# Two of four attention heads are flipped by VectorE's 32x32 blocks and DMA, and the normalising moves to ScalarE

## The chip, the cores and the metric

One core of a Trainium2 chip runs the kernel. The metric is the device time of one execution in microseconds. The core's engines are TensorE (PE), VectorE (DVE), ScalarE (ACT), GpSimd (POOL) and SyncE (SP), which here only issues DMAs. Each works through its own instructions in order; semaphores hold them together.

## The reference

Sixteen graphs of 512 nodes with 128 features. A graph attention layer with four heads, a residual and a layernorm, then a dense masked attention, a residual and a layernorm:

```python
support = (inputs @ weight).reshape(b, n, H, D).transpose(0, 2, 1, 3)      # H = 4, D = 32
w = leaky(f1 + f2)                                                          # 512 x 512 a head
masked = jnp.einsum('bhik,bkj->bhij', w, adj)
attn = jnp.where(mask, jax.nn.softmax(jnp.where(mask, masked, -jnp.inf), axis=3), 0.0)
out = jnp.tanh(einsum(attn, support) + bias + inputs @ proj_w.T + proj_b)
x1 = _layernorm(x + out)
h = jnp.clip(scores * adj, 0.0, CLAMP_HI) - NEG_PENALTY * (1.0 - adj)       # scores = relu q . relu k
y = _layernorm(x1 + softmax(h) @ v)
```

## The kernel before

Work is staged in turns, one for each graph g, with two more at the end. Turn g computes the four heads of graph g, finishes the first layer of graph g - 1, and does the dense attention of graph g - 2. A turn has 20 slots: slots 0 to 3 hold the four 128-row tiles of the dense attention, slots 4 to 7 those of head 0, 8 to 11 of head 1, 12 to 15 of head 2, 16 to 19 of head 3. Every engine walks the slots with an order written by hand; constants say in which slot a job stands.

A head tile: TensorE makes the score (eight matmuls, L399, w as a high and a low part), VectorE finds zeros (L645) and masks (L655), ScalarE takes the exponential (L554), and three slots later (LAG_T) TensorE flips the tile by four transposes through the identity (`flip_tile`, L418) into one of two banks flip0 and flip1; ScalarE copies the flipped tile to probT (L565). Scores, masked values and probabilities have rings of four buffers (RING).

The part of graph g - 1, with the slots that matter here: `head_values` multiplies the flipped probabilities by the values on TensorE (slot VALUES = 3, L430); ScalarE copies them; `heads_job` flips them back (HEADS = 5, L439); VectorE scales them and adds the skip; ScalarE takes tanh (TANH = 6); VectorE adds the residual and makes the row statistics (RESIDUAL = 6, L704 and L711); GpSimd makes 1/std in `inverse_std` (L888, L890); VectorE normalises x1 (CENTRE = 9, L739); TensorE flips x1 and makes q, k and v (slots 14 to 18). The dense part ends with a second inverse_std and with the output's normalising on VectorE (WRITE_OUT = 16, L720).

GpSimd's order in a turn is: cap (L910), split of head 1, inverse_std for x1, split of head 2, inverse_std for the output, split of head 3, adj_r (L934), split of the next graph's head 0. A split turns w into w_hi and w_lo (L874, L881) and must be done before the head's first score. The split of head 2 also waits for the score of slot 7, that of head 3 for slot 11.

Side jobs of TensorE (f2, f1, sp0, sp1, o0 to o3, x1t, q, k, v) share one bank, side; each waits until the one before has been read. SP issues all loads in order; the f2 rows go through DRAM and come back as f_all, 4 x 256 KB a turn (L368).

Of the kernel before, what the change touches and what calls it, by code (L numbers as in the profile page):

```python
# [17 lines left out]

# [11 lines left out]
H, D = 4, 32  # L30
# [4 lines left out]
LAG_C = LAG_T - 1  # L35
DENSE = 0
# [4 lines left out]
VALUES = 3  # L41
HEADS = 5
SECOND = 1
SECOND_LATER = 3
# [10 lines left out]
TANH = 6  # L55
RESIDUAL = 6
CENTRE = 9
# [27 lines left out]

class Turn:


    def __init__(self, g, before):
# [16 lines left out]
        self.side = {name: self.side_base + i for i, name in enumerate(self.job.values())}  # L106
        supports = [name for name in self.job.values() if name[-3:-1] == "sp"]
# [3 lines left out]
        self.base = before.base + NB * before.dense + H * NB * before.heads if before else 0  # L111

# [43 lines left out]
def build(nc, x, xT, adj, w0, u0, v0, bias0, projT, proj_b, wvT, bv, wkT, bk, wqT, bq, out):  # L156
    with ExitStack() as ctx:
# [14 lines left out]
        uv_row = sb("uv_row", [P, 2, P])  # L172
        w_f = sb("w_f", [P, D])
        bias_rows = sb("bias_rows", [P, 2, P])
# [20 lines left out]
        f2_all = [sb(f"f2_all{i}", [P, H, N]) for i in range(2)]  # L195
# [14 lines left out]
        prob = [sb(f"prob{i}", [P, N]) for i in range(RING)]  # L210
        probT = [sb(f"probT{i}", [P, NB, N]) for i in range(H + 1)]
# [9 lines left out]
        rstd = sb("rstd", [P, NB])  # L221
        x1 = sb("x1", [P, NB, P])
# [12 lines left out]
        rstd2 = sb("rstd2", [P, NB])  # L235
        out_sb = sb("out_sb", [P, NB, P])

# [16 lines left out]
        s_f2_all = [sem(f"f2_all_loaded{i}") for i in range(2)]  # L254
# [16 lines left out]
        s_side_read = sem("side_read")  # L271
# [4 lines left out]
        s_probT = sem("probT_ready")  # L276
        s_logit = sem("leaky_logit_ready")
# [26 lines left out]

        def bank(t, name):

            if t.g < GRAPHS:
                return side
            return {"k": headsT, "v": flip[0], "o0": score[0], "o1": score[1], "o2": score[2],
                    "o3": score[3]}.get(name, side)  # L310

        def loads(graph, parity):

            return (graph - parity) * 8 + (16 if parity else 0)

# [7 lines left out]
        def _(sp):  # L323
# [8 lines left out]
            sp.dma_start(uv_row[:, 1, :], v0.broadcast_to([P, P])).then_inc(s_uv, 16)  # L332

            for t in turns():
                g, q = t.g, 1 - t.p
                if t.next:
# [22 lines left out]
                    sp.wait_ge(s_side_read, t.side["f2"] + 1)  # L359
# [4 lines left out]
                    if t.prev:  # L364
                        sp.wait_ge(s_logit, g * H * NB)
                        sp.nop(nofuse=True)
                    for h in range(H):
                        sp.dma_start(f2_all[q][:, h, :].rearrange("p (b c) -> p b c", b=NB),  # L368
                                     f_dram[q:q + 1, :, h, :].broadcast_to([P, NB, P])).then_inc(s_f2_all[q], 16)

                if g + 2 < GRAPHS:
                    sp.wait_ge(s_side, (t.side["first_sp1"] if g == 0 else t.before.side["sp1"]) + 1)
                    sp.nop(nofuse=True)
                    load_xT(g + 2)

                if t.heads:
                    if t.prev:
                        sp.wait_ge(s_y, g)
                        sp.nop(nofuse=True)
                    sp.dma_start(x_sb[:], rows(x, g)).then_inc(s_x, 16)  # L380
                if t.dense:
# [6 lines left out]
        def _(pe):  # L388
# [15 lines left out]
            def dense_scores(t, s, i):  # L404
                pe.wait_ge(s_side_read, t.before.side["v" if t.g > GRAPHS else "k"] + 1)
# [4 lines left out]
            def flip_tile(t, s):  # L410
                n = t.tile(s)
                pe.wait_ge(s_exp, n + 1)
                if due(n - 1):
                    pe.wait_ge(s_probT, n - 1)
                elif n == 0:
                    pe.wait_ge(s_f2_copied, H - 1)
                for b in range(NB):
# [4 lines left out]
            def head_values(t):  # L422

                o = 1 - t.p
                pe.wait_ge(s_probT, t.tile(-1) + 1)
                if due(t.g - 1):
                    pe.wait_ge(s_x1, t.g - 1)
                for b in range(NB):
                    for h in range(H):
                        mm = nc.tensor.matmul(headsT[h * D:(h + 1) * D, :], support[o][:, b, h * D:(h + 1) * D],  # L430
                                              probT[h][:, :, b * P:(b + 1) * P],
# [10 lines left out]
            def side_job(t, name):  # L442
# [7 lines left out]
                if name[0] == "o":  # L450
                    pe.wait_ge(s_probT, t.tile(DENSE + int(name[1])) + 1)
                    pe.wait_ge(s_v, t.g - 1)
                into = bank(t, name)
                if into is not side and name[0] == "o":
                    pe.wait_ge(s_masked, t.tile(DENSE + int(name[1])) + 1)
                elif into is not side:
                    pe.wait_ge(s_side_read, t.side["x1t"] + 1)
                    pe.wait_ge(s_probT, t.tile(DENSE + NB - 1) + 1)
                elif due(t.side[name]):
                    pe.wait_ge(s_side_read, t.side[name])  # L460
                if name == "f2":
                    for b in range(NB):
                        mm = nc.tensor.matmul(side[b * D:(b + 1) * D, 0:P], w_f[:], xT_now[:, b * P:(b + 1) * P],
                                              start=True, stop=True, tile_position=(0, b * D))
                elif name in ("sp0", "sp1", "first_sp0", "first_sp1"):
                    for b in range(2):
                        at = (2 * int(name[-1]) + b) * P
                        mm = nc.tensor.matmul(side[:, b * 2 * P:(b + 1) * 2 * P], xT_now[:, at:at + P], wp[:],
                                              start=True, stop=True)
                elif name == "f1":  # L470
                    mm = nc.tensor.transpose(side[:, 0:P], f_rows[:], ident[:])
                elif name == "x1t":
                    for b in range(NB):
                        mm = nc.tensor.transpose(side[:, b * P:(b + 1) * P], x1[:, b, :], ident[:])
# [41 lines left out]
        def _(act):  # L516
            def side_out(t, name):

                act.wait_ge(s_side, t.side[name] + 1)
# [454 lines left out]
```

## Time and profile before

| | |
|---|---|
| median of 3 runs | 935.16 us (930.33 to 935.4) |
| profiled execution | 934.79 us, span 932.9 us |
| mean granted TensorE clock | 0.991 |
| TensorE, matmuls | 897.0 us busy |
| VectorE / ScalarE / GpSimd | 646.5 / 707.4 / 545.1 us busy |

The span is the time from the first to the last instruction of the profiled execution; its own time is 1.9 us more. Busy time says how full an engine is, not whether something waits for it.

### The profile page before, as it was taken

The page shows a single profiled execution, that of the slowest core. Times are in us where ns is not written, and L with a number is a line of the kernel's source. Part 1 is how long each engine was busy: PE and PEld are TensorE (multiplying, and loading weights), DVE is VectorE, ACT ScalarE, POOL GpSimd, SP SyncE. Part 2 cuts the span into 40 slices and gives each one's busy share as a digit, 9 for nine tenths or more (in the row PEclk, how much of TensorE's full clock was granted, in tenths as well). Part 3 has the DMA queues.
Part 4 walks back from the last instruction along what each step waited for, and adds up shares of the span by engine and source line. Part 5 has one row for each costly group of instructions (what it writes and reads, how often), then busy time and mean ns, then how long its engine had stood idle before and what let it go on. Part 6 is the DMA issues. An engine that isn't in the chain of part 4 may idle for free. (4 is left out here: it accounts for less than half of the span.)

```text
span 932.9 us, 15962 instructions
## 1 busy us (share of the span) xinstructions
PE 897.0 (96%) x5080; PEld 682.0 (73%) x5080; DVE 646.5 (69%) x1662; ACT 707.4 (76%) x1488; POOL 545.1 (58%) x402
## 2 busy tenths in 40 slices
PE   5989999999999999999999999999999999999975
PEld 2776778686877868777786877868687786877843
DVE  3554777677767768767676777768776776877664
ACT  4867788777878877787877878877787887777643
POOL 3756657574774847467484765757477484746310
PEclk9999999999999999999999999999999999999998
DMA  4223030211312022131211213031132202200000
GB/s 141 43 78 109 6 71 1 79 50 57 72 57 53 19 67 62 58 71 35 62 33 61 68 57 69 3 80 48 57 72 57 62 11 67 50 12 13 12 1 23
DMA packets 63346, 47.75 MB, mean 51 GB/s; under 512 B 2720, under 2 KB 53024, under 8 KB 63264
## 3 DMA queue, kind: packets, MB, share of 16 engines
q1 hardware_dynamic: 62832, 46.15, 19.1%
q8 instruction: 42, 0.69, 0.3%
q10 hardware_dynamic: 432, 0.59, 0.2%
q14 instruction: 40, 0.33, 0.1%
HBM read 41.55 MB, written 5.18 MB: 50 GB/s over the span
## 5 line engine op out<-in xcount | busy, mean ns | idle before, releaser
L399 PE MATMUL score<-adj_r,w_hi 128*128 128x512 f32 x1024 | 313.9, 428 | 4.4 <-POOL w_lo L881 2.4
L881 POOL TENSOR_TENSOR w_lo<-w,w_hi 128x1024 fp32r<-128x1024 f32 x126 | 301.6, 2394 | 10.3
L645 DVE TENSOR_SCALAR zero_pen<-score 128x512 bf16<-128x512 f32 x256 | 175.5, 685 | 164.7 <-PE score L399 164.4
L399 PE MATMUL score<-adj_r,w_lo 128*128 128x512 f32 x1024 | 277.8, 393 | 0.0
L554 ACT ACTIVATE prob<-neg_h,neg_max 128x512 f32<-128x512 f32 x256 | 184.4, 720 | 83.8 <-DVE neg_max L655 81.6
L565 ACT COPY probT<-flip 128x512 f32<-128x512 f32 x320 | 185.1, 579 | 81.0 <-PE flip L418 79.7
L399 PEld LDWEIGHTS score<-adj_r,w_lo 128*128 128x128 f32 x1024 | 192.8, 188 | 44.3
L399 PEld LDWEIGHTS score<-adj_r,w_hi 128*128 128x128 f32 x1024 | 178.5, 189 | 56.6 <-issue 27.1
L418 PEld LDWEIGHTS flip<-ident,prob 128*128 128x128 f32 x1280 | 158.5, 140 | 69.0 <-issue 31.6
L582 ACT ACTIVATE w<-f_all,f,row_scale 128x512 f32<-128x512 f32 x252 | 200.3, 814 | 3.2 <-issue 3.2
L655 DVE CUSTOM_DVE_ANT_0 neg_h<-score,zero_pen 128x512 f32<-128x512 f32 x256 | 177.0, 692 | 34.5 <-DVE zero_pen L645 1.2
L418 PE MATMUL flip<-ident,prob 128*128 128x128 f32 x1280 | 191.6, 272 | 1.4 <-ACT prob L550 0.9
L874 POOL CAST w_hi<-w 128x1024 fp32r<-128x1024 f32 x126 | 131.2, 1041 | 92.6 <-ACT w L582 64.6
L910 POOL TENSOR_SCALAR cap<-adj_sb 128x2048 bf16<-128x2048 f32 x16 | 30.4, 1901 | 135.8 <-issue 135.6
L888 POOL TENSOR_SCALAR var_eps<-mean_var 128x4 f32<-128x4 f32 x32 | 7.6, 236 | 129.3 <-DVE mean_var L711 129.3
L407 PE MATMUL score<-kT,qT 128*128 128x512 f32 x128 | 65.1, 594 | 0.8 <-DVE v_sb L766 0.8
L550 ACT ACTIVATE prob<-neg_h,d_neg_max 128x512 f32<-128x512 f32 x64 | 46.2, 723 | 24.4 <-DVE d_neg_max L671 24.4
L430 PE MATMUL headsT<-probT,xw 128*32 128x512 f32 x512 | 59.9, 610 | 3.2 <-ACT probT L565 3.2
L484 PE MATMUL side<-v_sb,probT 128*128 128x128 f32 x448 | 59.6, 276 | 0.0
L484 PEld LDWEIGHTS side<-v_sb,probT 128*128 128x128 f32 x448 | 54.4, 192 | 0.1
L934 POOL TENSOR_SCALAR adj_r<-adj_sb,row_zero 128x512 fp32r<-128x512 f32 x64 | 44.1, 705 | 12.5 <-DVE row_scale L832 11.0
L554 ACT ACTIVATION_READ_ACCUMULATOR prob<-neg_h,neg_max 128x1 f32 x256 | 48.4, 189 | 0.0
(87 smaller groups left out, 767.7 us busy)
## 6 DMA issues: line engine op xcount, KB each, us to landing
adj_sb<-in_adj SPq DMA_DIRECT2D x15, 1024.0 KB, 5.7
f_all<-f_rows_dram SPq DMA_DIRECT2D x60, 256.0 KB, 9.9
xT_sb<-in_xT SPq DMA_DIRECT2D x16, 256.0 KB, 13.4
x_sb<-in_x SPq DMA_DIRECT2D x16, 256.0 KB, 7.4
out<-out_sb SPq DMA_DIRECT2D x16, 256.0 KB, 2.5
f_rows_dram<-f_rows SPq DMA_DIRECT2D x15, 64.0 KB, 1.5
adj_sb<-in_adj ACTq DMA_DIRECT2D x2, 256.0 KB, 7.2
adj_sb<-in_adj SPq DMA_DIRECT2D x2, 256.0 KB, 8.0
```

What stands on the lines that cost most here:

```text
L399: mm = nc.tensor.matmul(score[s % RING][:], part[:, b, i * P:(i + 1) * P], adj_r[t.p][:, b, :], start=(part is w_hi[k] and b == 0), stop=( ...
L407: nc.tensor.matmul(score[s % RING][:], qT[:, i * P:(i + 1) * P], kT[:], start=True, stop=True).then_inc(s_score, 1)
L418: mm = nc.tensor.transpose(flip[s % 2][:, b * P:(b + 1) * P], prob[s % RING][:, b * P:(b + 1) * P], ident[:])
L430: mm = nc.tensor.matmul(headsT[h * D:(h + 1) * D, :], support[o][:, b, h * D:(h + 1) * D], probT[h][:, :, b * P:(b + 1) * P], start=(b == ...
L484: mm = nc.tensor.matmul(into[:, 0:P], probT[t.group(DENSE)][:, i, b * P:(b + 1) * P], v_sb[:, b, :], start=(b == 0), stop=(b == NB - 1))
L554: op = nc.scalar.activation(prob[s % RING][:], neg_h[s % RING][:], ACT.Exp, scale=-1.0, bias=neg_max[t.p][:, i, h:h + 1], accum_out=sums[t ...
L565: nc.scalar.copy(probT[t.group(s)][:, s % NB, :], flip[s % 2][:]).then_inc(s_probT, 1)
L582: nc.scalar.activation(w[h % 2][:, b, :], f2, ACT.Prelu, scale=row_scale[p][:, b:b + 1], bias=f1[p][:, b, h:h + 1], alpha=SLOPE).then_inc( ...
L645: nc.vector.tensor_scalar(zero_pen[s % 2][:], score[s % RING][:], 0.0, -BIG, ALU.is_equal, ALU.mult).then_inc(s_pen, 1)
L655: nc.vector.tensor_tensor_reduce(neg_h[s % RING][:], score[s % RING][:], zero_pen[s % 2][:], -1.0, BIG, ALU.add, ALU.min, neg_max[t.p][:, ...
L874: nc.gpsimd.tensor_copy(w_hi[h % 2][:, part, :], w[h % 2][:, part, :]).then_inc(s_hi_pool, 1)
L881: nc.gpsimd.tensor_tensor(w_lo[h % 2][:, part, :], w[h % 2][:, part, :], w_hi[h % 2][:, part, :].bitcast(F32), ALU.subtract).then_inc(s_lo, 1)
```

## The change: what it does

The tiles of heads 1 and 2 are no longer flipped by TensorE. Two slots after a tile's mask (LAG_B), VectorE transposes its 32x32 blocks in SBUF (`flip_blocks`), and after a head's fourth tile SP issues 16 DMAs of 64 KB that put the blocks in place in probT (`move_blocks`). `head_values` waits for these DMAs and reads the two heads by another access pattern; it stands in slot 4 now, HEADS in 6, TANH and RESIDUAL in 7, CENTRE in 10. Side jobs use three banks: sp1 and q go to flip0, x1t and v to flip1. f2_all has one buffer with a semaphore for each head, and its loads stand apart in SP's order. ScalarE normalises x1 and the output by Identity with a scale and a bias; for the bias GpSimd computes -mean x 1/std. ScalarE reads side jobs ahead of a slot's exponential.

```diff
-VALUES = 3
-HEADS = 5
+VALUES = 4
+HEADS = 6
-SECOND_LATER = 3
+SECOND_LATER = 2
-TANH = 6
-RESIDUAL = 6
-CENTRE = 9
+TANH = 7
+RESIDUAL = 7
+CENTRE = 10
+PLACES = {"sp1": "flip0", "x1t": "flip1", "q": "flip0", "v": "flip1"}
...
@@ Turn.due_now
-        return [s - lag] if self.has_tile(s - lag) else []
+        moved = FIRST_MOVED <= s - lag < END_MOVED
+        return [s - lag] if self.has_tile(s - lag) and not moved else []
...
@@ SP
+            def load_f2(t, h):
+                g, q = t.g, 1 - t.p
+                sp.wait_ge(s_logit, NB * (t.unit(h) + 1))
...
+            def move_blocks(t, h):
+                unit = t.moved_unit(h)
+                sp.wait_ge(s_blocks, NB * (unit + 1))
+                if due(t.g):
+                    sp.wait_ge(s_value, t.g)
+                sp.nop(nofuse=True)
+                for k, a in itertools.product(range(QS), range(QS)):
+                    c = (a + k) % QS
+                    sp.dma_start(probT[h][c * Q:(c + 1) * Q, :, a * P:(a + 1) * P],
+                                 turned[unit % 2][a * Q:(a + 1) * Q, c::QS, :]).then_inc(moves(unit)[0], 16)
...
+                    load_f2(t, 0)
+                    load_f2(t, 1)
...
                     sp.dma_start(x_sb[:], rows(x, g)).then_inc(s_x, 16)
+                if t.next:
+                    load_f2(t, 2)
...
                     load_xT(g + 2)
+                if t.next:
+                    load_f2(t, 3)
+                if t.heads:
+                    for h in MOVED:
+                        move_blocks(t, h)
...
@@ TensorE
-                pe.wait_ge(s_probT, t.tile(-1) + 1)
+                pe.wait_ge(s_probT, t.flip_no(-1) + 1)
+                for h in MOVED:
+                    pe.wait_ge(*moves(t.before.moved_unit(h)))
...
+                        if h in MOVED:
+                            probs = probT[h][:, b, :].rearrange("p (a i r) -> p i a r", a=QS, i=NB)
...
@@ ScalarE (two new functions, this one and write_out like it)
+            def centre_x1(t):
+                act.wait_ge(s_rstd, 2 * t.g)
+                if t.dense:
+                    act.wait_ge(*read(t, "o3"))
+                for b in range(NB):
+                    op = nc.scalar.activation(x1[:, b, :], chain[:, b, :], ACT.Identity, scale=rstd[:, b:b + 1],
+                                              bias=centre[:, b:b + 1])
+                op.then_inc(s_x1, 1)
...
@@ VectorE
+            def flip_blocks(t, s):
+                h, i = UNITS[s - s % NB], s % NB
+                unit = t.moved_unit(h)
+                dve.wait_ge(s_exp, t.tile(s) + 1)
+                if i == 0 and due(unit - 1):
+                    dve.wait_ge(*moves(unit - 2))
+                nc.vector.transpose(out=turned[unit % 2][:, :, i * Q:(i + 1) * Q],
+                                    in_=prob[s % RING][:].rearrange("p (k r) -> p k r", r=Q)).then_inc(s_blocks, 1)
...
+                    if t.heads and FIRST_MOVED <= s - LAG_B < END_MOVED:
+                        flip_blocks(t, s - LAG_B)
                     if t.has_tile(s):
...
@@ GpSimd, inverse_std
                 nc.gpsimd.tensor_scalar(shifted[:], total[:, :, 1], EPS, None, ALU.add).then_inc(s_shift, 1)
-                pool.wait_ge(s_shift, g)
+                nc.gpsimd.tensor_scalar(centre[:], total[:, :, 0], -1.0, None, ALU.mult).then_inc(s_shift, 1)
+                pool.wait_ge(s_shift, 2 * g - 1)
                 nc.gpsimd.tensor_tensor(scale[:], shifted[:], half[:], ALU.pow).then_inc(done, 1)
+                pool.wait_ge(s_shift, 2 * g)
+                pool.wait_ge(done, 2 * g - 1)
+                pool.nop(nofuse=True)
+                nc.gpsimd.tensor_tensor(centre[:], centre[:], scale[:], ALU.mult).then_inc(done, 1)
```

## Rows read from the trace of the kernel before

**Rows 1.** The page, part 1: busy time of each engine.

```profile
PE 897.0 (96%) x5080; PEld 682.0 (73%) x5080; DVE 646.5 (69%) x1662; ACT 707.4 (76%) x1488; POOL 545.1 (58%) x402
```

**Rows 2.** Stretches: us, busy per engine (x instructions), granted clock, DMA share, GB/s.

```profile
398.00:448.00 50.00, 49.80 (x280) 39.78 (x273) 35.04 (x92) 40.08 (x84) 34.44 (x25) 1.00 0.23 60
73.00:75.00 2.00, 2.00 (x12) 0.52 (x16) 0.00 (x0) 2.00 (x6) 1.92 (x2) 0.57 0.33 39
```

**Rows 3.** Who waited for whom: us in total, times, longest.

```profile
PE score L399 <- POOL w_lo L881: 2.4, 1, 2.4
```

**Rows 4.** A steady turn in time, TensorE: start us, us, instruction, idle before.

```profile
406.00 0.60 PE L439 MATMUL headsT<-ident,headsT_sb 128*128 128x128 f32 x4
406.35 1.17 PE L399 MATMUL score<-adj_r,w_hi 128*128 128x512 f32 x4
...
409.55 1.17 PE L399 MATMUL score<-adj_r,w_hi 128*128 128x512 f32 x4
...
423.62 1.17 PE L399 MATMUL score<-adj_r,w_hi 128*128 128x512 f32 x4
...
425.56 0.60 PE L418 MATMUL flip<-ident,prob 128*128 128x128 f32 x4
...
426.02 1.17 PE L399 MATMUL score<-adj_r,w_hi 128*128 128x512 f32 x4
...
433.31 1.18 PE L399 MATMUL score<-adj_r,w_hi 128*128 128x512 f32 x4
...
442.31 1.16 PE L479 MATMUL side<-wv_sb,x1T 128*128 128x128 f32 x8 [0.20 <-ACT kT L529]
...
451.30 3.64 PE L430 MATMUL headsT<-probT,xw 128*32 128x512 f32 x32
...
461.32 0.60 PE L439 MATMUL headsT<-ident,headsT_sb 128*128 128x128 f32 x4
```

**Rows 5.** Groups of instructions: busy us, mean ns of one, idle before.

```profile
L565 ACT COPY probT<-flip 128x512 f32<-128x512 f32 x320 | 185.1, 579 | 81.0 <-PE flip L418 79.7
...
L669 DVE TENSOR_REDUCE d_max<-neg_h 128x1 f32<-128x512 f32 x64 | 43.9, 687 | 2.2
...
L890 POOL TENSOR_TENSOR rstd<-var_eps,half 128x4 f32<-128x4 f32 x32 | 33.3, 1042 | 2.7
...
L888 POOL TENSOR_SCALAR var_eps<-mean_var 128x4 f32<-128x4 f32 x32 | 7.6, 236 | 129.3 <-DVE mean_var L711 129.3
```

**Rows 6.** VectorE in time, heads 1 and 2 of the same turn.

```profile
424.27 0.68 DVE L645 TENSOR_SCALAR zero_pen<-score 128x512 bf16<-128x512 f32 x1
...
425.76 0.69 DVE L645 TENSOR_SCALAR zero_pen<-score 128x512 bf16<-128x512 f32 x1
```

**Rows 7.** VectorE in time: the output's normalising, steady turn and end.

```profile
436.89 2.51 DVE L720 TENSOR_SCALAR out_sb<-y,mean_var,rstd 128x128 f32<-128x128 f32 x4
...
929.01 1.11 DVE L720 TENSOR_SCALAR out_sb<-y,mean_var,rstd 128x128 f32<-128x128 f32 x4 [1.55 <-POOL rstd L890]
```

**Rows 8.** SP in time: issuing the store of f_rows, one transfer of 64 KB.

```profile
454.42 0.34 SPq L361 DMA_DIRECT2D f_rows_dram<-f_rows  x1
```

**Rows 9.** DMA issues: KB each, median us from issue to landing.

```profile
f_rows_dram<-f_rows SPq DMA_DIRECT2D x15, 64.0 KB, 1.5
```

**Rows 10.** The view of the tile f_all: its 60 loads.

```profile
DMA to landing us min/median/max: 7.3/9.9/16.5
```

**Rows 11.** GpSimd in time, the same turn.

```profile
412.78 0.24 POOL L888 TENSOR_SCALAR var_eps<-mean_var 128x4 f32<-128x4 f32 x1 [5.25 <-DVE mean_var L711]
...
414.11 1.04 POOL L874 CAST w_hi<-w 128x1024 fp32r<-128x1024 f32 x1
...
421.05 0.23 POOL L888 TENSOR_SCALAR var_eps<-mean_var 128x4 f32<-128x4 f32 x1
```

**Rows 12.** TensorE in time, after two idle times (in brackets).

```profile
63.74 1.20 PE L399 MATMUL score<-adj_r,w_hi 128*128 128x512 f32 x4 [2.41 <-POOL w_lo L881]
...
72.93 5.34 PE L430 MATMUL headsT<-probT,xw 128*32 128x512 f32 x32 [2.10 <-ACT probT L565]
```

More of the change, by code:

```diff
@@ L35 @@
 LAG_C = LAG_T - 1
+LAG_B = 2
+MOVED = (1, 2)
+FIRST_MOVED, END_MOVED = NB + MOVED[0] * NB, 2 * NB + MOVED[-1] * NB
+Q = 32
+QS = P // Q
 DENSE = 0
@@ L106, in __init__ @@
         self.side = {name: self.side_base + i for i, name in enumerate(self.job.values())}
+        places = END_PLACES if g >= GRAPHS else PLACES
+        self.place = {name: places.get(name, "side") for name in self.job.values()}
+        self.read_end = dict(before.read_end) if before else dict.fromkeys(BANKS, 0)
+        self.read_no = {}
+        for name, place in self.place.items():
+            self.read_no[name] = self.read_end[place]
+            self.read_end[place] += 1
         supports = [name for name in self.job.values() if name[-3:-1] == "sp"]
@@ L111, in __init__ @@
         self.base = before.base + NB * before.dense + H * NB * before.heads if before else 0
+        self.flip_base = before.flip_base + NB * before.dense + (H - len(MOVED)) * NB * before.heads if before else 0
     def has_tile(self, s):
@@ L194, in build @@
         f_rows = sb("f_rows", [P, P])
-        f2_all = [sb(f"f2_all{i}", [P, H, N]) for i in range(2)]
+        f2_all = sb("f2_all", [P, H, N])
         xw = [sb(f"xw{i}", [P, NB, 2 * P]) for i in range(2)]
@@ L210, in build @@
         prob = [sb(f"prob{i}", [P, N]) for i in range(RING)]
+        turned = [sb(f"turned{i}", [P, N // Q, P]) for i in range(2)]
         probT = [sb(f"probT{i}", [P, NB, N]) for i in range(H + 1)]
@@ L253, in build @@
         s_f2_stored = sem("f2_stored")
-        s_f2_all = [sem(f"f2_all_loaded{i}") for i in range(2)]
+        s_f2_all = [sem(f"f2_all_loaded{h}") for h in range(H)]
+        s_moved = [sem(f"head{h}_blocks_moved") for h in MOVED]
         s_stored = sem("out_stored")
@@ L270, in build @@
         s_side = sem("side_done")
-        s_side_read = sem("side_read")
+        s_read = {name: sem(f"{name}_read") for name in BANKS}
         s_pen = sem("zero_pen_ready")
@@ L303, in build, with read, moves @@
         weights_loaded = 16 * WEIGHT_LOADS
+        banks = dict(zip(BANKS, (side, flip[0], flip[1], headsT, *score)))
         def bank(t, name):
[L307 to L310, printed above, removed]
+            return banks[t.place[name]]
+        def read(t, name):
+            return s_read[t.place[name]], t.read_no[name] + 1
         def loads(graph, parity):
             return (graph - parity) * 8 + (16 if parity else 0)
+        def moves(unit):
+            return s_moved[unit % len(MOVED)], 16 * QS * QS * (unit // len(MOVED) + 1)
         def rows(dram, graph):
@@ L404, in dense_scores @@
             def dense_scores(t, s, i):
-                pe.wait_ge(s_side_read, t.before.side["v" if t.g > GRAPHS else "k"] + 1)
+                pe.wait_ge(*read(t.before, "q"))
+                pe.wait_ge(*read(t.before, "k"))
+                if t.g > GRAPHS:
+                    pe.wait_ge(*read(t.before, f"o{i}"))
                 pe.wait_ge(s_masked, t.tile(s) - RING + 1)
@@ L416, in flip_tile @@
                     pe.wait_ge(s_f2_copied, H - 1)
+                used = (t if s >= END_MOVED else t.before).read_end[f"flip{s % 2}"]
+                if due(used):
+                    pe.wait_ge(s_read[f"flip{s % 2}"], used)
                 for b in range(NB):
@@ L517, in side_out @@
             def side_out(t, name):
+                into = bank(t, name)
                 act.wait_ge(s_side, t.side[name] + 1)
@@ L528, in side_out @@
                 elif name == "k":
-                    op = nc.scalar.activation(kT[:], bank(t, name)[:], ACT.Relu, bias=bk_col[:, 0:1])
+                    op = nc.scalar.activation(kT[:], into[:], ACT.Relu, bias=bk_col[:, 0:1])
                 else:
                     at = 2 * int(name[-1])
-                    into = support[t.p] if name[:5] == "first" else support[1 - t.p]
-                    nc.scalar.copy(into[:, at:at + 2, :], side[:].rearrange("p (b n) -> p b n", b=2)[:, :, 0:P])\
+                    to = support[t.p] if name[:5] == "first" else support[1 - t.p]
@@ L545, in exp_tile @@
                 act.wait_ge(s_masked, n + 1)
-                if due(n - RING + 1):
-                    act.wait_ge(s_flip, n - RING + 1)
+                last = s - RING if t.dense or not NB <= s < 2 * NB else s - NB - RING
+                if FIRST_MOVED <= last < END_MOVED:
+                    act.wait_ge(s_blocks, t.block_no(last) + 1)
+                elif due(n - RING + 1):
+                    act.wait_ge(s_flip, t.flip_no(last) + 1)
                 if s < NB:
@@ L625, in _ @@
                                              accum_out=rowsum[:, b:b + 1]).then_inc(s_rowsum, 1)
-                    if s == VALUES and t.heads:
+                    if s == NEXT_HEAD and t.heads:
                         for unit, b in LOGITS[s]:
@@ L858, in _ @@
                         job, blocks = stats2_at[s]
-                        dve.wait_ge(s_side_read, t.side[job] + 1)
+                        dve.wait_ge(*read(t, job))
                         row_stats(y2, stats2, mean_var2, s_stats2, g - 1, blocks)
```

156 lines of the change are left out of this document (83 added, 73 removed).

## Prediction

> **What bounds the kernel now.** I read the busy shares first, then TensorE's share in a steady stretch, then who TensorE waits for, then one steady turn in order of time. TensorE is busy for 96% of the span, VectorE for 69%, ScalarE for 76%, GpSimd for 58% [rows 1]. Between 398 and 448 us TensorE is busy for 49.8 of 50 us at the full granted clock, 2.4 GHz [rows 2]. Its only wait for GpSimd's w_lo in the whole run is one of 2.4 us [rows 3]. So a steady turn is TensorE's instruction stream: 461.32 - 406.00 = 55.32 us from one heads job to the next [rows 4]. Work taken off TensorE pays until the next engine is late, and that engine has to be looked for stage by stage.
>
> **What is removed from TensorE.** One flip of a tile takes 426.02 - 425.56 = 0.46 us from its start to the start of the next score [rows 4]; TensorE's busy figure would be larger, but its records overlap. Heads 1 and 2 are eight tiles a turn: 8 x 0.46 = 3.68 us. With a lag of three slots these are the flips in slots 11 to 18: one ahead of slot 12, four in slots 12 to 15, three in 16 to 18. The job v gets a bank of its own and no longer waits for kT's reader: 0.20 us a turn [rows 4].
>
> **ScalarE** loses eight copies of 0.579 us a turn [rows 5] and gets eight operations on 128 columns. No row has such an operation with a scale and a bias; above, each is bounded by the 512-wide copy, so ScalarE's work doesn't grow; from below it gives back up to 4.6 us. It is not the late engine either way, and neither end changes the sum.
>
> **VectorE** loses the normalising of x1 and the output and gets eight block flips of 128x512. No such flip is in the trace. The nearest row is a one-input pass over the same 128x512 numbers in SBUF, 0.687 us [rows 5]. A head tile costs VectorE 425.76 - 424.27 = 1.49 us [rows 6]; with a flip it is 2.18 us. TensorE's slot 13 to 15 without a flip is (433.31 - 426.02) / 3 - 0.46 = 1.97 us on average [rows 4]. VectorE therefore falls behind 0.2 us a slot, some 2 us in eight slots; the ring of four score banks lets it lag by more than that, and it catches up while TensorE does the dense tiles and the head values. I cost the flips at nothing. The cover ends when a flip takes some 1.3 us.
>
> A flip could also collide with GpSimd. The output's normalising, SBUF to SBUF, took 2.51 us for four in a steady turn and 1.11 us at the end, where GpSimd has no split to do [rows 7]: 0.35 us more for each. The Trainium skill (SBUF — State Buffer, section SBUF: two separate sides) says that VectorE's two-port modes and two-input operations share one port pair with GpSimd under an exclusive lock; the pair of times agrees. It speaks for taking the normalising off VectorE, and against the flips only if a flip runs in such a mode, which no run here shows. That is a rival below; in the sum both collisions are nothing.
>
> **The DMAs.** 16 transfers of 64 KB per head queue on SP. Issuing one such transfer took 0.34 us [rows 8], it landed in 1.5 us [rows 9]; the nearest rows for the volume, the f2 rows' 4 x 256 KB a turn, landed 9.9 us after their issue, 16.5 us at most [rows 10]. So a head takes 16 x 0.34 + 1.5 = 7 us at best, and 9.9 to some 15 us at the slow end. The last block of head 2 is flipped on VectorE in slot 17, by my times below near 438; head_values, now in slot 4 behind a score, a flip and o0, starts near 453. The cover is 15 us; I take 8 us and cost at nothing. Head 1's transfers come four slots earlier. Behind them on SP wait the output's store and the next adj load; the latter's first reader comes in the next slot 4, later still. The wait of the f2 loads for a logit puts only x and xT behind it, both needed a turn later or after slot 7.
>
> **What is moved, and where the gain goes.** VALUES, HEADS, TANH and RESIDUAL go one slot later. The head values swap places with slot 4's score, so slot 5 starts as before, but the heads job comes after slot 6's score, flip and o2: 409.55 - 406.35 = 3.20 us later [rows 4]. From the heads job to GpSimd's var_eps it was 412.78 - 406.00 = 6.78 us [rows 4, 11], through scale, skip, tanh, residual and statistics, with the same kinds of work between them one slot later. So var_eps comes at 412.78 + 3.20 = 415.98.
>
> GpSimd works in order, and head 2's split stands behind this. From var_eps to the split was 1.33 us, the split 421.05 - 414.11 = 6.94 us [rows 11]. inverse_std gets two more operations on 128x4: one like var_eps, 0.24 us, and a multiplication, between 0.24 us (var_eps) and 1.04 us (the power, the only such operation of two tensors) [rows 5]. I take 0.24, since a power is the costlier arithmetic, and 0.08 for its wait: + 0.56 us. Head 2's split ends at 421.05 + 3.20 + 0.56 = 424.81. TensorE would be at slot 12 at 423.62 - 0.46 = 423.16, and waits 1.65 us. Before, the split was 2.6 us early.
>
> Then the second inverse_std and head 3's split: 424.81 + 1.33 + 0.56 + 6.94 = 433.64. TensorE, from 424.81, needs 433.31 - 423.62 = 9.69, less four flips: it is at slot 16 at 432.66, and waits again, 0.98 us. Slot 16 starts at 433.64, 0.33 us later than before, although five flips are gone. What is left is three flips and v's wait, 1.38 + 0.20 us. **A turn gains 1.58 - 0.33 = 1.25 us of the 3.88 taken off**, and lasts 54.07 us, set by heads job, statistics, two inversions and two splits.
>
> **The sum**, against the profiled execution, 934.79 us (span 932.9; the median is 935.16, so nothing is to be shifted). Turns 2 to 14: 13 x 1.25 = 16.3 us. Turn 15 has fewer side jobs, so the same chain makes TensorE wait more: nothing. Turns 0 and 1 have no such chain ahead of slot 12: 8 x 0.46 each, 7.4 us. In turn 0 head 0's logits no longer wait for all four f2 loads; of the 2.4 us wait behind it [rows 3] I take half, 1.2 us. At the end the head values come behind a flip and o0, and three inversions in a row are longer: 3 us lost. Together 16.3 + 7.4 + 1.2 - 3 = 21.9 us.
>
> One more term: the clock. After an idle 2.1 us TensorE's granted clock fell to its lower level for a while, 0.57 on average over 2 us, and the head values took 5.34 us where they take 3.64; after an idle 2.4 us it did not fall [rows 2, 4, 12]. The new wait is 1.65 us. Where the clock falls, 1.7 us are lost, of which the wait at slot 16 swallows 0.98. If it falls in a quarter of 13 turns: 13 / 4 x 0.72 = 2.3 us. That leaves 19.6 us, **915 us**.
>
> **The rivals.** First, the full gain: GpSimd's chain is not last, because the statistics come earlier than I think. For it speaks that VectorE, on which the statistics hang, is busy for 69% only [rows 1]; against it the 2.6 us of slack against 3.2 us of delay. 16 x 3.68 + 14 x 0.20 + 1.2 - 3 = 60 us: 875 us.
>
> Second, slower: the flips hold GpSimd off. Some six of GpSimd's operations in the two splits on the path run beside flips; if each waits for half a flip, 0.35 us, to a whole one, 0.69 us, the chain grows by 2.1 to 4.1 us. It decides from 1.5 us a turn on. At 3.1 us: 915 + 13 x 3.1 = 955 us. For it, [rows 7]; against it, that pass of 0.687 us keeps its time beside GpSimd.
>
> Third, the transfers land late. At 16.5 us, the slowest of the f2 rows [rows 10], head_values waits 1.5 us and everything behind it moves: 915 + 15 x 1.5 = 937 us. The Trainium skill (DMA: Bandwidth & Descriptors, section Bandwidth) has transfers of 64 KB at 0.95 us each and advises 1 MiB or more; an estimate by that page is 16 x 0.95 = 15.2 us, just at the cover's end. No row here shows these transfers.
>
> **How the numbers follow.** The forecast with its spread has a chance of 0.6, the full gain 0.12, the held GpSimd 0.15, late transfers 0.1, anything else 0.03. Inside the forecast, the multiplication at its upper end makes each split on the path 0.8 us later, 1.6 us a turn, 13 x 1.6 = 21 us: 936 us. Statistics earlier by 1.5 us, still chain-bound, give 13 x 1.5 = 20 us: 895 us. The range of 893 to 941 us takes in these and the late transfers, and leaves out the full gain and most of the held GpSimd. A measurement can tell about 1% here, 9.4 us. Faster than 925.8: the full gain and most of the forecast, 0.64. Within 1%: the forecast's upper end, late transfers, 0.19. Slower: 0.17.
>
> **What would show it.** Right: TensorE waits for w_lo at slots 12 and 16 in every turn, 1 to 2 us each; heads jobs lie 54 us apart; ScalarE and VectorE stay under 85%. The chain of statistics would be wrong if TensorE's waits name something else or turns are near 51.5 us. The flips are wrongly costed if one takes over 1.3 us or w_lo's mean grows; the transfers, if the head values wait for a DMA.

## The result, and the profile after

The changed kernel takes 944.31 us (median; 942.82 to 946.94) against 934.92 us for the kernel before in the same session. The ratio of the runs is 1.0113 (95% interval 1.0087 to 1.0138; the medians alone give 1.0100). The forecast was 915 us, faster. Executions over 1.5% longer than the fastest of their kernel, three of ten in e11 below, are left out of every ratio. The profiled execution has a span of 941.3 us where before had 932.9.

The page's busy times, and from the groups of instructions the block flip:

```profile
PE 852.1 (91%) x4568; PEld 634.1 (67%) x4568; DVE 676.5 (72%) x1662; ACT 677.8 (72%) x1488; POOL 555.3 (59%) x466
...
L776 DVE STREAM_TRANSPOSE turned<-prob 128x512 f32<-128x512 f32 x128 | 90.2, 705 | 0.2 <-issue 0.2
```

TensorE is busy for 45 us less than before [rows 1], so the work was taken off; it now waits instead. No other engine is near full. Who waits for whom, after (us in total, times, longest):

```profile
PE score L468 <- POOL w_lo L982: 33.0, 28, 3.1
...
ACT scrap L735 <- DMA adj_sb<-in_adj: 27.0, 13, 7.6
...
PE headsT L511 <- DMA probT<-turned: 13.8, 13, 2.0
```

The first line was one wait of 2.4 us before [rows 3] and is the wait that was forecast; the other two were not in the forecast's sum. A steady turn after, TensorE in time, to be laid beside [rows 4]:

```profile
469.77 0.60 PE L519 MATMUL headsT<-ident,headsT_sb 128*128 128x128 f32 x4
...
485.40 1.20 PE L468 MATMUL score<-adj_r,w_hi 128*128 128x512 f32 x4 [1.46 <-POOL w_lo L982]
...
494.29 1.20 PE L468 MATMUL score<-adj_r,w_hi 128*128 128x512 f32 x4 [0.73 <-POOL w_lo L982]
...
514.82 3.64 PE L511 MATMUL headsT<-probT,xw 128*32 128x512 f32 x32 [0.92 <-DMA probT<-turned]
...
524.86 0.60 PE L519 MATMUL headsT<-ident,headsT_sb 128*128 128x128 f32 x4
```

The turn lasts 55.09 us: 54.17 plus the wait of 0.92 for the moved blocks. Why the blocks are late stands in VectorE's last flips of heads 1 and 2 and in SP's queue of the same turn:

```profile
491.07 0.70 DVE L776 STREAM_TRANSPOSE turned<-prob 128x512 f32<-128x512 f32 x1
...
499.18 0.71 DVE L776 STREAM_TRANSPOSE turned<-prob 128x512 f32<-128x512 f32 x1
```

```profile
486.34 0.36 SPq L386 DMA_DIRECT2D f_all<-f_rows_dram  x1
491.86 21.23 SPq L398 DMA_DIRECT2D probT<-turned  x32
513.18 0.54 SPq L453 DMA_DIRECT2D out<-out_sb  x1
513.82 0.48 SPq L424 DMA_DIRECT2D adj_sb<-in_adj  x1
514.39 0.50 SPq L428 DMA_DIRECT2D f_rows_dram<-f_rows  x1
```

32 moves hold SP for 21.23 us, 0.66 us each, and the adjacency load and the f2 rows' store come when they are through. Turn 1 shows what that costs once, SP, ScalarE and then TensorE:

```profile
45.56 21.79 SPq L398 DMA_DIRECT2D probT<-turned  x32
67.44 0.54 SPq L424 DMA_DIRECT2D adj_sb<-in_adj  x1
```

```profile
73.30 0.63 ACT L735 ACTIVATE scrap<-adj_sb 128x512 bf16<-128x512 f32 x1 [7.59 <-DMA adj_sb<-in_adj]
```

```profile
75.03 6.27 PE L511 MATMUL headsT<-probT,xw 128*32 128x512 f32 x32 [9.81 <-ACT probT L672]
...
237.29 5.34 PE L511 MATMUL headsT<-probT,xw 128*32 128x512 f32 x32 [1.98 <-DMA probT<-turned]
```

ScalarE stands in order behind the row sum of the late adjacency, so the copies of head 3 are late, TensorE idles 9.81 us, and the head values then take 6.27 us instead of 3.64, at a granted clock of 0.50 from 75 to 79 us. The second row is the longest wait of a later turn, and the granted clock behind it was at the lower level, 1.2 GHz (stretches: us, busy per engine, granted clock, DMA share, GB/s):

```profile
238.00:240.00 2.00, 2.00 (x16) 0.80 (x12) 0.00 (x0) 1.52 (x4) 2.00 (x2) 0.50 0.91 252
```

To see where the time went, I cut both runs at the first dense score of a turn, which the change does not move within a turn (the heads job would mislead: it comes one slot later). Turns 2 and 15, before:

```profile
113.38 1.02 PE L407 MATMUL score<-kT,qT 128*128 128x512 f32 x2
...
833.07 1.02 PE L407 MATMUL score<-kT,qT 128*128 128x512 f32 x2
```

and after:

```profile
116.63 1.02 PE L479 MATMUL score<-kT,qT 128*128 128x512 f32 x2
...
835.91 1.02 PE L479 MATMUL score<-kT,qT 128*128 128x512 f32 x2
```

| us against the kernel before | forecast | after | after, no moves (e9) |
|---|---|---|---|
| to the first dense score of turn 2 | -8.6 | +3.3 | -7.5 |
| 13 turns, 2 to 14 | -16.3 | -0.4 | -15.5 |
| turn 15 | 0 | +2.4 | +0.9 |
| the end | +3 | +3.1 | +2.8 |
| clock | +2.3 | in the rows above | in the rows above |
| span | -19.6 | +8.4 | -19.3 |

The last column is e9, described below, which leaves out the moves and so a part of the computation: nearly the whole forecast is there.

### The profile page after: what moved, and what is told of

It reads as the page before. It is cut to its first block and busy times, and to the rows that moved or that the text cites. A ratio compares the mean times of both kernels' runs of the same rounds, so it can differ in the third digit from the quotient of the medians.

```text
span 941.3 us, 15626 instructions
## 1 busy us (share of the span) xinstructions
PE 852.1 (91%) x4568; PEld 634.1 (67%) x4568; DVE 676.5 (72%) x1662; ACT 677.8 (72%) x1488; POOL 555.3 (59%) x466
## 5 line engine op out<-in xcount | busy, mean ns | idle before, releaser
L982 POOL TENSOR_TENSOR w_lo<-w,w_hi 128x1024 fp32r<-128x1024 f32 x126 | 300.6, 2386 | 10.3
L756 DVE TENSOR_SCALAR zero_pen<-score 128x512 bf16<-128x512 f32 x256 | 172.3, 673 | 169.7 <-PE score L468 168.0
L468 PEld LDWEIGHTS score<-adj_r,w_hi 128*128 128x128 f32 x1024 | 181.1, 190 | 105.0 <-POOL w_lo L982 44.8
L672 ACT COPY probT<-flip 128x512 f32<-128x512 f32 x192 | 110.4, 575 | 51.3 <-PE flip L493 50.0
L493 PEld LDWEIGHTS flip<-ident,prob 128*128 128x128 f32 x768 | 95.0, 140 | 52.3 <-issue 32.3
L493 PE MATMUL flip<-ident,prob 128*128 128x128 f32 x768 | 115.1, 272 | 1.7 <-ACT prob L657 1.6
L776 DVE STREAM_TRANSPOSE turned<-prob 128x512 f32<-128x512 f32 x128 | 90.2, 705 | 0.2 <-issue 0.2
L511 PE MATMUL headsT<-probT,xw 128*32 128x512 f32 x512 | 62.6, 632 | 23.6 <-DMA probT<-turned 13.8
L735 ACT ACTIVATE scrap<-adj_sb 128x512 bf16<-128x512 f32 x60 | 37.6, 627 | 27.0 <-DMA adj_sb<-in_adj 27.0
L511 PEld LDWEIGHTS headsT<-probT,xw 128*32 128x32 f32 x512 | 18.3, 115 | 56.4 <-issue 45.9
```

The source lines that it names most:

```text
L468: mm = nc.tensor.matmul(score[s % RING][:], part[:, b, i * P:(i + 1) * P], adj_r[t.p][:, b, :], start=(part is w_hi[k] and b == 0), stop=( ...
L493: mm = nc.tensor.transpose(flip[s % 2][:, b * P:(b + 1) * P], prob[s % RING][:, b * P:(b + 1) * P], ident[:])
L672: nc.scalar.copy(probT[t.group(s)][:, s % NB, :], flip[s % 2][:]).then_inc(s_probT, 1)
L756: nc.vector.tensor_scalar(zero_pen[s % 2][:], score[s % RING][:], 0.0, -BIG, ALU.is_equal, ALU.mult).then_inc(s_pen, 1)
L776: nc.vector.transpose(out=turned[unit % 2][:, :, i * Q:(i + 1) * Q], in_=prob[s % RING][:].rearrange("p (k r) -> p k r", r=Q)).then_inc(s_ ...
L982: nc.gpsimd.tensor_tensor(w_lo[h % 2][:, part, :], w[h % 2][:, part, :], w_hi[h % 2][:, part, :].bitcast(F32), ALU.subtract).then_inc(s_lo, 1)
```

## The experiments

Ratios are to the kernel before, each measured in the same session. "Start" is the first dense score of turn 2, "turn" the mean of the 13 turns behind it; both are from the profiled execution, and e11 has none, because its profiled execution took 940.6 us where the runs' median is 932.1.

| run | us | ratio, 95% | start | turn | TensorE's wait for moves | for w_lo |
|---|---|---|---|---|---|---|
| before | 934.92 | 1 | 113.38 | 55.36 | | 2.4 |
| after | 944.31 | 1.0113 (1.0087 to 1.0138) | 116.63 | 55.33 | 13.8 | 33.0 |
| e1 load just ahead of moves | 960.55 | 1.0282 (1.0248 to 1.0316) | 112.48 | 56.96 | 39.4 | 32.9 |
| e2 GpSimd's order | 907.65 | 0.9717 (0.9682 to 0.9751) | 112.88 | 53.15 | 21.3 | 2.1 |
| e3 runs of 2 KB | 935.86 | 1.0025 (0.9999 to 1.0051) | 111.83 | 54.97 | 10.7 | 33.0 |
| e4 = e1 + e2 + e3 | 951.51 | 1.0184 (1.0121 to 1.0248) | 112.76 | 56.78 | 52.0 | 2.1 |
| e5 load earlier | 938.67 | 1.0052 (1.0033 to 1.0071) | 112.28 | 55.12 | 16.7 | 33.3 |
| e6 = e2 + e3 | 898.98 | 0.9601 (0.9572 to 0.9630) | 115.59 | 52.39 | 14.0 | 2.0 |
| e7 = e2 + e3 + e5 | 895.12 | 0.9590 (0.9549 to 0.9632) | 108.15 | 52.55 | 17.2 | 2.1 |
| e8 = e7, 8 moves on ScalarE | 905.29 | 0.9686 (0.9661 to 0.9711) | 105.36 | 53.46 | | 2.1 |
| e9 no moves | 915.25 | 0.9800 (0.9758 to 0.9843) | 105.89 | 54.17 | | 32.9 |
| e10 before, slots shifted | 960.92 | 1.0292 (1.0256 to 1.0328) | 113.79 | 57.11 | | 11.2 |
| e11 normalising on VectorE | 932.10 | 0.9951 (0.9918 to 0.9985) | | | 3.2 | 16.3 |
| e12 = e7, 4 moves on ScalarE | 878.40 | 0.9405 (0.9360 to 0.9451) | 109.70 | 51.45 | 3.9 | 2.1 |
| e13 = e3 + e5, 4 on ScalarE | 917.12 | 0.9840 (0.9792 to 0.9889) | 105.17 | 54.17 | 2.9 | 33.2 |
| e14 only 4 on ScalarE | 922.08 | 0.9893 (0.9857 to 0.9929) | 111.54 | 54.23 | | 33.1 |

An empty field in the last two columns means that the wait is not among those that the profile lists.

**e1: the adjacency load just ahead of the moves.**

```diff
+                if 0 <= g and g + 2 < GRAPHS:          # ahead of move_blocks
+                    sp.wait_ge(s_cap, g + 1)
+                    sp.dma_start(adj_sb[t.p][:], rows(adj, g + 2)).then_inc(s_adj[t.p], 16)
```

> The changed kernel, but SP issues the load of adj for graph g + 2 ahead of the block moves of turn g, once cap of graph g is made. Theory: SP's queue is the cause of the lost start: ScalarE's waits for adj (27.0 us in all) go, and in turn 1 the head values wait for the moves of turn 0 alone, until 69 to 70 us and not 75 us; steady turns stay at 55.4 us, since their wait is for the moves. 936 to 939 us. Rival: ScalarE's waits are hidden in turn 1 too and the copies come late for another reason: within 2 us of the changed kernel, 942 to 946 us.

Neither: slower by another 16 us. ScalarE's waits for adj_sb are gone, but the 1 MB goes into the same DMA engines as the moves: their busy share is 0.99 where the load and a turn's first moves run together (DMA issues, then a stretch; the last two figures are DMA share and GB/s).

```profile
adj_sb<-in_adj SPq DMA_DIRECT2D x15, 1024.0 KB, 13.4
```

```profile
500.00:505.00 5.00, 4.28 (x18) 2.97 (x17) 4.74 (x10) 4.46 (x10) 4.92 (x7) 1.00 0.99 255
```

TensorE's wait for moves grows to 39.4 us, 8.3 at most. The load lands in 13.4 us where it took 5.8, but the moves are not shown to be the reason: in e5, where it goes out 14 us ahead of the first move (471.23 and 485.61 us in a turn), it takes 12.1 us. The place of the load was wrong, not yet the theory.

**e2: head 2's split ahead of the first inversion on GpSimd.**

```diff
-                if t.prev and not t.later:
+                if t.prev and not t.heads:
                     inverse_std(mean_var, ...)
                 if t.heads:
                     split(t, 2)
-                if t.later:
+                if t.prev and t.heads:
                     inverse_std(mean_var, ...)
```

> The changed kernel, but GpSimd makes head 2's split ahead of the first inverse_std. Theory (the chain of statistics, two inversions and two splits sets slots 12 and 16): both waits for w_lo, 1.44 and 0.72 us a turn, go; the head values then wait for the moves, which last 29.4 us from slot 12's start, so a turn keeps the first of the two: 53.9 us, 924 to 927 us. Rival: the moves alone set a turn, and whatever is gained at slot 12 is waited for at the head values: 942 to 946 us.

Better than any of these. The two waits a turn are gone, and the turn falls by 55.33 - 53.15 = 2.18 us. That this equals the two waits of 1.46 and 0.73 is chance, because the waits for moves grew at the same time, from 13.8 to 21.3 us. With the moves off the path the order is worth 54.17 - 51.45 = 2.72 us a turn (e13 and e12 below), more than the idle time that the profile names, because TensorE's records overlap where it doesn't wait. The theory took the moves to last 29.4 us from slot 12 as before; it was 493.23 - 464.47 = 28.8 us in a turn of this run. No wait for x1 took the place of the two, so GpSimd's order was free; the chain that the forecast drew through it was real.

**e3: moves in runs of 2 KB**, still 32 a turn (turned is written in another order by the flips).

```diff
-    sp.dma_start(probT[h][c * Q:(c + 1) * Q, :, a * P:(a + 1) * P], turned[..][a * Q:(a + 1) * Q, c::QS, :])
+    sp.dma_start(probT[h][c * Q:(c + 1) * Q, a, :], turned[..][a * Q:(a + 1) * Q, c * NB:(c + 1) * NB, :])
```

> The changed kernel with the blocks laid out so that each of the 32 moves a turn copies one run of 2 KB per partition and not four of 512 B; same bytes, same number of DMAs. Theory: SP's 0.66 us for a move is paid by the runs; it falls to 0.35 to 0.45 us, the moves of a turn take 11 to 14 us and not 21.2, no head values wait for them, the adj load comes 8 us earlier: steady turns of 54.2 us, 918 to 924 us. Rival: the time is paid by the DMA whatever its shape: 0.6 us or more still, 942 to 946 us.

The median issue stays at 591 ns (601 after), so SP pays per transfer, not per run. Yet the kernel gains 8 us by the medians; in the profiled executions, which lie 10.6 us apart, it is 4.8 at the start and 4.6 over 13 turns. The moves end a little sooner (32 hold SP for 20.8 us, the mean of 16 turns, instead of 21.2).

**e4: the three together.**

> The three edits together. Theory: neither GpSimd's chain nor SP's queue is late, so TensorE's own stream is a turn again: 51.5 to 52 us a turn, 880 to 890 us. Rival: a further limit (VectorE at 42 of 52 us, or ScalarE's normalising) takes the place: above 900 us.

The time is in the rival's range, but for another cause than VectorE or ScalarE: the load ahead of the moves spoils it, as in e1, with 52.0 us of waits for moves.

**e5: the load some 15 us earlier**, right behind the xT load (the lines of e1, ahead of the last f2 load).

> The kernel after, with the adjacency load for the graph after next issued some 15 us earlier, right behind the xT load, so that it has landed before the first move and no longer stands behind the moves on SP; nothing is left out. Theory (the load queued behind 21 us of moves costs the start of the run, turn 1 above all, and little later): ScalarE's waits for adj_sb go from 27.0 us to under 3, the f2 row store lands in about 2 us instead of 5.5, the heads job of turn 2 comes by 131 us instead of 136.00, the steady turn stays near 55 us because GpSimd's chain and the moves still set it: 935 to 940 us. Rival (the waits for adj_sb lie beside other work): 942 to 946 us. Rival (any place that the 1 MB load is put in collides with another transfer, as just ahead of the moves): above 948 us.

The theory holds: ScalarE's waits for adj_sb are no longer listed, the f2 store lands in 2.1 us instead of 5.5, and the start comes 4.4 us sooner. The load itself takes 12.1 us to land instead of 5.8, but ScalarE no longer waits for it. The steady turn keeps its waits for moves.

**e6, e7, e8: sums of edits**; e8 issues 8 of head 2's moves from ScalarE's queue, four in slot 18, four in 19.

```diff
+                    if t.heads and s in (18, 19):       # ScalarE, behind the exponential
+                        move_late(t, s - 16)            # 4 of head 2's moves
```

> Two single edits together: head 2's split ahead of the first inversion on GpSimd, and moves in runs of 2 KB instead of 512 B, still 32 a turn; nothing is left out. Theory (the two act on different waits: GpSimd's chain and the landing of the moves): 907.7 us less the 8 to 9 us that the runs of 2 KB gave alone, 898 to 901 us, TensorE's wait for moved blocks from 21.3 us to about 10. Rival (the runs of 2 KB gave their 8 us at the start and in GpSimd's chain only, which the order has already taken): 905 to 909 us.

> The three together: head 2's split first on GpSimd, runs of 2 KB, and the adjacency load right behind the xT load. Theory (the late adjacency load is a loss of its own, worth 5 to 9 us at the start): 890 to 896 us. Rival (it lies beside other work): within 3 us of the run with the first two edits.

> The three, and 8 of head 2's 16 moves issued by ScalarE's own queue, four in slot 18 and four in slot 19, so that SP issues 24 a turn instead of 32. Theory (what is left of TensorE's wait for moved blocks is SP's issue time, 0.6 us a move): that wait goes to under 2 us and the run is 3 to 8 us below the one with three edits. Rival (eight issues of 0.5 to 0.6 us hold ScalarE 4 to 5 us a turn, and the copies of head 3 and the exponentials behind them are late): 5 to 20 us above it.

e6 and e7 fall in the theory's ranges. In e7's trace the start comes 7.4 us sooner than in e6, but the turns are 0.16 us longer, and the medians differ by 3.9 us only, about the spread of their runs: the earlier load is clearest at the start. e8 met its rival: the waits for moves are gone, and ScalarE is late instead:

```profile
ACT probT L691 <- issue: 27.8, 17, 3.1
...
PE flip L498 <- issue: 24.4, 30, 2.1
```

"issue" is here the time in which ScalarE hands out its four moves, up to 3.1 us at a stretch, and TensorE waits for its flip bank behind that.

**e9: no moves.** The head values of heads 1 and 2 read the flipped blocks where they lie, so this kernel leaves out a part of the transpose.

```diff
-                            probs = probT[h][:, b, :].rearrange("p (a i r) -> p i a r", a=QS, i=NB)
+                            probs = turned[h - MOVED[0]][:, b * QS:(b + 1) * QS, :]
```

> The kernel after without its 32 moves a turn: the head values of heads 1 and 2 read the blocks of turned where VectorE's flips left them, so the output is not the reference's; flips, slots, side jobs, GpSimd's order and the normalising on ScalarE stay. Theory (all that the moves cost, their issue, their landing and the adjacency load and f2 store queued behind them, is what the prediction left out; the chain over GpSimd is as predicted): turns near 54.2 us with no wait for a DMA, ScalarE's waits for adj_sb gone, the first dense score of turn 2 at 111 to 113 us instead of 116.63: 920 to 927 us. Rival (turns of 55 us have another cause, such as the clock or VectorE): 935 us or more. Rival (the prediction's own sum, 915 us, was right but for the moves): 912 to 918 us.

915.25 us: under the theory's range, inside that of the prediction's own sum. The head values of turn 1, the first dense scores of turns 2 and 15, and the one wait that is left in a turn:

```profile
66.91 0.62 PE L495 MATMUL headsT<-probT,xw 128*32 128x512 f32 x1 [2.09 <-ACT probT L656]
...
105.89 1.02 PE L464 MATMUL score<-kT,qT 128*128 128x512 f32 x2
...
810.09 1.02 PE L464 MATMUL score<-kT,qT 128*128 128x512 f32 x2
```

```profile
PE score L453 <- POOL w_lo L966: 32.9, 28, 3.1
```

(810.09 - 105.89) / 13 = 54.17 us a turn; the forecast had 54.07.

**e10: the kernel before with the slots shifted and nothing else.**

```diff
-VALUES = 3
-HEADS = 5
+VALUES = 4
+HEADS = 6
```

(with TANH, RESIDUAL and CENTRE one slot later, SECOND_LATER = 2, and the logits that stood with the head values left in slot 3)

> The kernel before with only the slots shifted: head values in slot 4, heads job in slot 6, tanh, residual and statistics in 7, normalising one slot later; every tile is flipped on TensorE, all else as before. By the prediction's chain head 2's split then ends 3.20 us later, at 424.25 on its time scale, where TensorE is at slot 12 at 423.62: a wait for w_lo of 0.63 us a turn, none at slot 16. Theory: 935 + 14 x 0.63 + 1 to 3 at the end = 943 to 947 us. Rival (statistics do not come later by all of the 3.20 us, so GpSimd keeps its slack): 934 to 938 us.

Two to three times the price expected: 26 us instead of 8 to 12, and a turn of 57.11 us, 1.75 more.

```profile
PE score L400 <- POOL w_lo L882: 11.2, 15, 2.4
...
PE side L485 <- ACT f_rows L524: 9.1, 13, 1.0
```

The wait for w_lo is 0.50 to 0.53 us in a steady turn, where the chain said 0.63 (the 11.2 us hold one of 2.4 us in turn 1, as before, and one of 2.2 in turn 15). Another 9.1 / 13 = 0.70 a turn is o0, which shares its bank with f2 and used to have the head values between. In the changed kernel that second wait does not appear; there ScalarE reads the side banks ahead of its exponential. Some 0.5 us I did not follow.

**e11: normalising back on VectorE**, with the short inversion.

```diff
-                nc.gpsimd.tensor_scalar(centre[:], total[:, :, 0], -1.0, None, ALU.mult)
...
-                nc.gpsimd.tensor_tensor(centre[:], centre[:], scale[:], ALU.mult)
```

> The kernel after with the normalising of x1 and of the output back on VectorE, and the inversion without its two extra operations; nothing is left out. Theory (each inversion on the chain is 0.5 to 0.56 us shorter, twice a turn): TensorE's waits for w_lo fall from 33.0 us to about 18, turns by 1.0 to 1.1 us; x1 in turn 1 comes earlier too, 2 us: 926 to 931 us. Rival (VectorE, with eight flips a turn besides, and GpSimd's splits, which it slows with the output's normalising, give it back): 938 to 946 us.

The ratio of 0.9951 to 934.5 us makes 929.9 us, in the theory's range; the median of all ten runs, 932.1 us, lies just above it. Of the profiled execution, 940.6 us, I read only the waits:

```profile
PE flip L493 <- DVE v_sb L865: 17.9, 13, 2.8
PE score L468 <- POOL w_lo L982: 16.3, 15, 2.6
```

The waits for w_lo halve, as the chain says, and TensorE waits 17.9 us for v's bias on VectorE in their place.

**e12: e7 with 4 moves on ScalarE**, two in slot 18 and two in 19.

> The run with three edits (order on GpSimd, runs of 2 KB, adjacency load earlier), and 4 of head 2's 16 moves on ScalarE's queue, two in slot 18 and two in slot 19. Theory (eight such issues took too much of ScalarE, four fit into its gaps and still cut the wait for moved blocks): the wait falls from 17.2 us to under 5, ScalarE's copies are late by less than in the run with eight, 885 to 891 us. Rival (any issue on ScalarE shows up behind it): 896 to 904 us.

Better than the theory, and the fastest kernel of the study: 878.40 us. Its one wait for moves, and turns 2 and 15:

```profile
PE headsT L516 <- DMA probT<-turned: 3.9, 1, 3.9
```

```profile
109.70 1.02 PE L484 MATMUL score<-kT,qT 128*128 128x512 f32 x2
...
778.61 1.02 PE L484 MATMUL score<-kT,qT 128*128 128x512 f32 x2
```

(778.61 - 109.70) / 13 = 51.45 us a turn.

**e13 and e14: what separates the changed kernel from the forecast.** e13 is e12 without e2's order; e14 has only the 4 moves on ScalarE.

> The kernel after with GpSimd's order as it is, and the three edits that concern the moves: runs of 2 KB, the adjacency load behind the xT load, and 4 of head 2's 16 moves on ScalarE's queue; nothing is left out. Theory (the moves' issue, landing and place on SP are all that separates the kernel after from the forecast, as the run without moves says): turns of 54.1 to 54.3 us, waits for w_lo twice a turn as before, no wait for moved blocks: 913 to 920 us. Rival (real moves take something besides, memory ports or the clock, which leaving them out also removed): 925 to 935 us.

> The kernel after with one edit: 4 of head 2's 16 moves on ScalarE's queue, in slots 18 and 19, runs of 512 B and the adjacency load behind the moves as they were. Theory (SP's issue time of 0.6 us a move is what makes the moves late, so 2.4 us less of it a turn suffices for the steady turns, and the start keeps its loss): wait for moved blocks under 3 us, turns of 54.2 to 54.5 us, first dense score of turn 2 still above 114: 925 to 932 us. Rival (landing in runs of 512 B matters as much): waits for moved blocks of 6 us or more, 934 to 942 us.

e13 comes to 917.12 us with the whole computation in place, so moves off the path cost next to nothing. TensorE's waits in it, to be laid beside those of the changed kernel:

```profile
PE score L473 <- POOL w_lo L1004: 33.2, 28, 3.1
...
PE headsT L516 <- DMA probT<-turned: 2.9, 1, 2.9
```

e14 gets 22 of the 27 us by taking four issues off SP alone, better than its theory: no wait for moves is listed, the turn is 54.23 us, and the start keeps a loss of 6.4 us against e13. In turn 1 ScalarE waits 4.2 us for the adjacency load behind the moves; the runs of 512 B, the other difference, are not told apart from it. SP in a steady turn of e13:

```profile
457.18 0.39 SPq L449 DMA_DIRECT2D adj_sb<-in_adj  x1
465.76 0.37 SPq L386 DMA_DIRECT2D f_all<-f_rows_dram  x1
471.25 19.04 SPq L400 DMA_DIRECT2D probT<-turned  x28
490.39 0.53 SPq L458 DMA_DIRECT2D out<-out_sb  x1
491.67 0.34 SPq L429 DMA_DIRECT2D f_rows_dram<-f_rows  x1
```

## Why the prediction was wrong

**The step that failed is "The DMAs": "I take 8 us and cost at nothing".** Three terms of it were short.

- The issue. I took 0.34 us from a single store [rows 8]; a move took 0.60 us at the median and 0.66 from start to start, so 16 x 0.66 = 10.6 us a head. I took 5.4.
- The queue. I gave each head the queue for itself. Head 1's first move goes out at 491.86, right behind its last flip, so its 16 end at 491.86 + 10.6 = 502.5; head 2's last flip ended at 499.18 + 0.70 = 499.88, and its moves wait 2.6 us.
- The landing took 2.1 us (1.5 in [rows 9]).

2.6 + 10.6 + 2.1 = 15.3 us from flip to landing, not 8. The cover was 514.82 - 0.92 - 499.88 = 14.0 us, near my 15. The wait worked out is 1.3 us, a little too much, since the landing counts from an issue's start: the head values follow 1.7 us behind the end of the last issue at 513.09. Measured were 0.92 us in this turn and 13.8 / 13 = 1.06 on average. Twelve of the 13 waits, 12.3 us, fall in the 13 turns, and behind one of them, that of 1.98 us, the clock was low and the head values took 1.7 us longer. That is 14.0 of the 15.1 us which the 13 turns lack, 13 x (55.33 - 54.17); the rest I did not follow.

**"The next adj load ... later still" failed too.** In turn 1 the load stands behind 21.8 us of moves and ScalarE waits 7.59 us for it. Against e9 the start is 116.63 - 105.89 = 10.7 us later. The idle time ahead of turn 1's head values is 7.7 us longer (9.81, against 2.09 in e9) and the head values 2.6 us longer, 10.3 together. e5 mends 4.4 of this by the load alone, and TensorE then waits 3.7 us for the moves in turn 1; e13 mends all of it.

**The third rival, late transfers, was the right mechanism.** Its wait of 1.5 us a turn was larger than the 1.06 measured, and it lacked the loss at the start, hence 937 and not 944; a chance of 0.1 was too little. That its 16 x 0.95 = 15.2 us come so near to the 15.3 above is luck: a move took 0.66 us, and the rest was waiting behind head 1 and one landing. The Trainium skill (DMA: Bandwidth & Descriptors, section Issuing engines are not separate DMA queues) says that issuing on several engines saves only the time to initiate a DMA, usually small relative to the DMA. For one move the trace agrees, 0.60 us of issue beside 2.1 us to landing. For sixteen in a row it differs: the issues add up to 10.6 us, and moving 4 of 32 to ScalarE's queue was worth 22 us (e14).

**What held.**

- TensorE's saving of 3.88 us a turn: with both the moves and GpSimd's order mended the turn is 51.45 us (e12), the forecast's full gain being 55.32 - 3.88 = 51.44. The first rival had 875 us for it; e12 measured 878.40.
- The chain: waits of 1.46 and 0.73 us at slots 12 and 16, forecast 1.65 and 0.98; turn 54.17, forecast 54.07. e9 and e13 show it with the waits, e2 and e12 without. From the heads job to var_eps it is 476.55 - 469.77 = 6.78 us, as forecast, and from there to the split 1.83 us, where 1.33 + 0.56 were forecast:

```profile
476.55 0.25 POOL L989 TENSOR_SCALAR var_eps<-mean_var 128x4 f32<-128x4 f32 x1 [9.23 <-DVE mean_var L832]
...
478.38 1.04 POOL L975 CAST w_hi<-w 128x1024 fp32r<-128x1024 f32 x1
```

- The block flip: 0.705 us, forecast 0.687, and GpSimd was not held off: its w_lo takes 2386 ns on average, and 2394 before. The second rival falls.
- The end: +3.1 us, forecast +3.

**What did not come, and a piece of luck.** The waits of some 1.4 us were not followed by a lower clock: the 13 turns of e9 last between 54.08 and 54.42 us. Among the waits for moves one of 1.98 us was followed by it (granted 0.50, 238 to 240 us), and one of 1.96 us at 790.85 in the same run was not (granted 1.00, 792 to 796 us). So no run shows the forecast's term of 2.3 us for a clock that falls behind the waits for w_lo. That e9 comes within half a microsecond of the forecast is partly luck: the missing 2.3 us make up for 1.1 us less gain at the start, 0.8 less in the turns and 0.9 lost in turn 15.

## What to carry to other kernels

Cost a batch of small transfers by its queue: the issue of one times their number, plus what stands ahead, plus one landing; and look for whoever waits on the loads behind the batch. A price read from a single transfer with another shape can be half the true one, so a cover of less than twice the sum is a bound to carry in the range, not nothing. Where two mechanisms each lengthen a turn, mend both: here mending the moves gave 27 us (e13), GpSimd's order 37 (e2), and both 66 (e12).

## What the hardware showed that was not expected

- Issuing a move of 64 KB between 32 and 32 partitions of SBUF took SP 0.60 us at the median, in runs of 512 B (601 ns) and of 2 KB (591 ns) alike; on ScalarE's queue it took 613 ns (e8). The store of 64 KB by 128 partitions took 0.34 us alone (e13, as in [rows 8]) and 0.50 right behind other issues (after).
- Runs of 2 KB instead of 512 B between SBUF and SBUF were worth 8 us here, with the landing at 2.0 instead of 2.1 us and 20.8 instead of 21.2 us of SP's time for 32 of them. Whether that is all of it was not settled.
- A load of 1 MB just ahead of moves landed in 13.4 us instead of 5.8, and TensorE waited up to 8.3 us for the last moves (e1). The same load right behind the xT load, 14 us ahead of the first move, took 12.1 us (e5). What makes it slow in both places was not looked for.
